# Alternating transposes and dense products one by one on TensorE in a recommender kernel

**Trace summary.** One profiled execution on the slowest core, in us unless ns is written; L12 is line 12 of the kernel. 1 busy time (PEld: TensorE's weight loads), 2 busy tenths in 40 slices (PEclk: granted clock), 3 DMA queues, 4 the chain that ended last, 5 costly groups with the idle time before them and its releaser, 6 DMA issues.

```text
span 392.5 us, 7784 instructions
## 1 busy us (share of the span) xinstructions
PE 370.1 (94%) x2446; PEld 287.1 (73%) x2446; DVE 327.6 (83%) x581; ACT 248.6 (63%) x710; POOL 270.0 (69%) x284
## 2 busy tenths in 40 slices
PE   0698999999999999999999999998999999999997
PEld 0476687777777777787778778776777777687754
DVE  4788787788887788888789898999989999998673
ACT  4666665766766757656767567666666676576523
POOL 5887887876877577788758875878887687851000
PEclk9999999999999999999999999999999999999999
DMA  7676865765766466666655664666656577760000
GB/s 229 190 244 187 260 180 162 207 180 158 188 171 166 139 176 168 199 166 156 176 150 159 169 198 113 165 164 188 162 156 203 121 160 163 151 98 0 1 2 0
DMA packets 22542, 61.04 MB, mean 156 GB/s; under 512 B 4816, under 2 KB 5198, under 8 KB 22520
## 3 DMA queue, kind: packets, MB, share of 16 engines
q0 software_dynamic: 13312, 44.42, 44.0%
q1 hardware_dynamic: 8796, 15.33, 13.2%
q10 hardware_dynamic: 412, 1.07, 0.9%
HBM read 59.98 MB, written 0.83 MB: 155 GB/s over the span
## 4 chain that ended last, share of the span: by engine, by line
PE 80%; POOL 7%; issue 6%; DVE 3%; DMA 2%; ACT 1%; DVEq 0%
PE acc L675 18%; PE acc L676 18%; PE acc L677 17%; PE tps L661 17%; PE rps L650 9%; POOL gath L320 6%; DMA gath<-table,idx 1%; POOL wlo L306 1%; PE rps L716 1%; DVE xlo L540 1%; DVE stats L596 1%; DMA kept<-xs 1%; PE tps L725 0%; DVE prod L515 0%; DVE prod L512 0%
## 5 line engine op out<-in xcount | busy, mean ns | idle before, releaser
L320 POOL DMA_INDIRECT gath<-table,idx x208 | 206.0, 990 | 64.4 <-issue 54.2
L410 ACT CAST xhi<-tps 128x512 fp32r<-128x512 f32 (+1 forms) x170 | 99.1, 584 | 112.5 <-PE tps L661 111.9
L675 PE MATMUL acc<-xhi,whi 128*128 128x512 f32 (+1 forms) x340 | 148.3, 436 | 0.9 <-DVE xlo L540 0.9
L531 DVE SCALAR_TENSOR_TENSOR x<-rps,gath 128x512 f32<-128x512 f32 (+3 forms) x208 | 118.5, 585 | 27.9 <-PE rps L650 21.3
L540 DVE TENSOR_TENSOR xlo<-tps,xhi 128x512 fp32r<-128x512 f32 (+1 forms) x170 | 116.4, 685 | 22.2 <-ACT xhi L410 21.3
L676 PE MATMUL acc<-xlo,whi 128*128 128x512 f32 (+1 forms) x340 | 134.0, 394 | 0.0
L677 PE MATMUL acc<-xhi,wlo 128*128 128x512 f32 (+1 forms) x340 | 133.5, 393 | 0.0
L661 PE MATMUL tps<-ident,x 128*128 128x128 f32 x680 | 104.3, 276 | 4.4 <-DVE xlo L540 4.3
L650 PEld LDWEIGHTS rps<-dense,xd 126*128 126x128 bf16 x680 | 39.4, 99 | 58.2 <-issue 52.6
L650 PE MATMUL rps<-dense,xd 126*128 (+1 forms) x680 | 68.2, 223 | 14.0 <-DVE xd L467 10.4
L661 PEld LDWEIGHTS tps<-ident,x 128*128 128x128 f32 x680 | 72.2, 142 | 5.9 <-issue 5.5
(11 more groups left out here) (59 smaller groups left out, 102.0 us busy)
## 6 DMA issues: line engine op xcount, KB each, us to landing
wraw<-w1t SPq DMA_DIRECT2D x43, 256.0 KB, 2.6
gath<-table,idx POOLq DMA_INDIRECT x208, 3.7
dense<-parts SPq DMA_DIRECT2D x27, 84.0 KB
parts<-dense SPq DMA_DIRECT2D x1, 803.9 KB, 6.2
dense<-d ACTq DMA_DIRECT2D x1, 535.9 KB, 5.0
kept<-d ACTq DMA_DIRECT2D x1, 504.0 KB
kept<-x SPq DMA_DIRECT2D x1, 504.0 KB
dense<-parts SPq DMA_DIRECT2D x3, 47.9 KB
```

The lines of the kernel that those rows point to most:

```text
L320: nc.gpsimd.indirect_dma_start(gath[:, f % NA, t, :], None, table, bass.IndirectOffsetOnAxis(ap=idx[:, f, t:t + 1], axis=0)).then_inc(gath ...
L410: nc.scalar.copy(xhi[0:w, u % NXT, :], tps[u % 2][0:w, :]).then_inc(hi_done, 1)
L531: last = nc.vector.scalar_tensor_tensor(out=x[:, u % NX, :, o:o + n], in0=rps[u % 2][:, :, o:o + n], scalar=0.0, in1=gath[:, f % NA, g * H ...
L675: nc.tensor.matmul(acc[t][g][:], hi, xhi[0:w, j % NXT, :], start=(kt == 0), stop=False)
```

**Timings so far.**

| the profiled execution | |
|---|---|
| span | 392.5 us |
| median of the timed runs | 392.63 us |
| TensorE matmuls busy | 370.1 us (94%) |
| TensorE weight loads busy | 287.1 us (73%) |
| VectorE busy | 327.6 us (83%), 92.21 us of the 100 us from 200 to 300 us |
| ScalarE, GpSimd busy | 248.6 us (63%), 270.0 us (69%) |
| chain that ended last, share of TensorE | 80% |
| dense product L650: matmul, weight load, mean of one | 223 ns, 99 ns (98 ns from 100 to 300 us) |
| transpose L661: matmul, weight load, mean of one | 276 ns, 142 ns (141 ns from 100 to 300 us) |
| layer 1 L675: matmul, weight load, mean of one | 436 ns, 190 ns |
| one unit's dense products and transposes, single records | dense 222 ns mean, transposes 272 to 279 ns |
| granted TensorE clock, mean | 0.998 |

**Reference program.**

```python
E = emb_tables[:, X, :]
A = jnp.transpose(E, (1, 0, 2, 3))
P = A * jnp.swapaxes(A, 1, 2)
fm2 = jnp.einsum('bijd,ij->b', P, mask)[:, None]
dnn = A.reshape(A.shape[0], DNN_IN)                       # 1024 x 10816
dnn = dnn + jax.nn.relu(X_dense @ dense_W.T + dense_b)
h = jax.nn.relu(_bn(dnn @ W1.T + b1, g1, beta1))          # 256 wide
h = jax.nn.relu(_bn(h @ W2.T + b2, g2, beta2))
out = h @ Wout.T + bout
return jax.nn.sigmoid(fm1 + fm2 + out)
```

**Change tried.** Within a step, TensorE's instructions change their order: transpose 0, dense product 0, transpose 1, dense product 1 and so on, where four dense products and then four transposes stood. Each wait stands ahead of the first transpose or the first dense product of its unit, and each signal stands behind the last, as before. Layer 1 follows, unchanged; so do the other engines.

```diff
-            def dense_products(base, j):
+            def dense_product(base, j, q):
                 kt, g = unit(j)
                 w = width(kt)
-                if j in SPLIT_WAITS:
-                    pe.wait_ge(split_done, SPLIT_WAITS[j])
-                if kt >= D_FIRST // P and j % (2 * D_PIECE // P) == 0:
-                    pe.wait_ge(dense_in, ...)
-                if j >= 2:
-                    pe.wait_ge(x_done, base + (j - 1))
+                if q == 0:
+                    (the same three waits)
                 cols = ...
-                for q in range(HALF):
-                    t = g * HALF + q
-                    last = nc.tensor.matmul(rps[j % 2][:, q, 0:w], xd[0:SPLIT_K, t * P:(t + 1) * P],
-                                            dense[0:SPLIT_K, cols], start=True, stop=True)
-                last.then_inc(r_done, 1)
+                t = g * HALF + q
+                ins = nc.tensor.matmul(rps[j % 2][:, q, 0:w], xd[0:SPLIT_K, t * P:(t + 1) * P],
+                                       dense[0:SPLIT_K, cols], start=True, stop=True)
+                if q == HALF - 1:
+                    ins.then_inc(r_done, 1)
-            def transposes(base, j):
+            def transpose(base, j, q):
                 w = width(unit(j)[0])
-                pe.wait_ge(x_done, base + (j + 1))
-                if j >= 2:
-                    pe.wait_ge(lo_done, base + (j - 1))
-                for q in range(HALF):
-                    last = nc.tensor.transpose(tps[j % 2][0:w, q * P:(q + 1) * P], x[:, j % NX, q, 0:w], ident[:])
-                last.then_inc(t_done, 1)
+                if q == 0:
+                    (the same two waits)
+                ins = nc.tensor.transpose(tps[j % 2][0:w, q * P:(q + 1) * P], x[:, j % NX, q, 0:w], ident[:])
+                if q == HALF - 1:
+                    ins.then_inc(t_done, 1)
             def step(base, j):
-                if j + R_AHEAD < NU:
-                    dense_products(base, j + R_AHEAD)
-                if 0 <= j + T_AHEAD < NU:
-                    transposes(base, j + T_AHEAD)
+                for q in range(HALF):
+                    if 0 <= j + T_AHEAD < NU:
+                        transpose(base, j + T_AHEAD, q)
+                    if j + R_AHEAD < NU:
+                        dense_product(base, j + R_AHEAD, q)
                 if j >= EARLY:
                     layer1(base, j)
```

More of the change, by code:

```diff
@@ L630, in stay_warm @@
                     nc.tensor.matmul(tps[1][:], xd[0:SPLIT_K, 0:P], xd[0:SPLIT_K, 0:HB], start=True, stop=True)
-            def dense_products(base, j):
+            def dense_product(base, j, q):
                 kt, g = unit(j)
                 w = width(kt)
-                if j in SPLIT_WAITS:
-                    pe.wait_ge(split_done, SPLIT_WAITS[j])
-                if kt >= D_FIRST // P and j % (2 * D_PIECE // P) == 0:
-                    pe.wait_ge(dense_in, base * (16 * PARTS // TURN) + 16 * PARTS * (kt // (D_PIECE // P)))
-                if j >= 2:
-                    pe.wait_ge(x_done, base + (j - 1))
-                cols = slice(kt * P, kt * P + w) if isinstance(base, int) else bass.ds(base * (P // 2) + kt * P, P)
-                for q in range(HALF):
-                    t = g * HALF + q
-                    last = nc.tensor.matmul(rps[j % 2][:, q, 0:w], xd[0:SPLIT_K, t * P:(t + 1) * P],
-                                            dense[0:SPLIT_K, cols], start=True, stop=True)
-                last.then_inc(r_done, 1)
@@ L654, in transposes @@
-            def transposes(base, j):
-                w = width(unit(j)[0])
-                pe.wait_ge(x_done, base + (j + 1))
-                if j >= 2:
-                    pe.wait_ge(lo_done, base + (j - 1))
-                for q in range(HALF):
-                    last = nc.tensor.transpose(tps[j % 2][0:w, q * P:(q + 1) * P], x[:, j % NX, q, 0:w], ident[:])
-                last.then_inc(t_done, 1)
+                if q == 0:
+                    if j in SPLIT_WAITS:
+                        pe.wait_ge(split_done, SPLIT_WAITS[j])
+                    if kt >= D_FIRST // P and j % (2 * D_PIECE // P) == 0:
+                        pe.wait_ge(dense_in, base * (16 * PARTS // TURN) + 16 * PARTS * (kt // (D_PIECE // P)))
+                    if j >= 2:
+                        pe.wait_ge(x_done, base + (j - 1))
@@ new lines, in dense_product @@
+                cols = slice(kt * P, kt * P + w) if isinstance(base, int) else bass.ds(base * (P // 2) + kt * P, P)
+                t = g * HALF + q
[4 more added lines that the diff above has]
+            def transpose(base, j, q):
+                w = width(unit(j)[0])
+                if q == 0:
+                    pe.wait_ge(x_done, base + (j + 1))
+                    if j >= 2:
+                        pe.wait_ge(lo_done, base + (j - 1))
+                ins = nc.tensor.transpose(tps[j % 2][0:w, q * P:(q + 1) * P], x[:, j % NX, q, 0:w], ident[:])
+                if q == HALF - 1:
+                    ins.then_inc(t_done, 1)
```

**Effect.** New time over old: 1.0236, so slower.

The changed kernel takes 402.16 us (median of 4 runs, 400.89 to 402.99) against 392.26 us before: 9.9 us or 2.4% slower, ratio 1.0236 with a 95% interval of 1.0193 to 1.0279. The profiled execution has a span of 401.2 us, 8.7 us more than before.

The account below looks back on a forecast made before the run. TensorE was taken to set the pace, with VectorE hardly holding it up. From 392.26 us, 5 us saved on first transposes less 1 us given back for VectorE led to a predicted 388.5 us, range 384.5 to 399 us.

Parts of the forecast that it names:

- What a transpose costs: Inside a unit, four transposes take 0.36 us from start to start, 0.09 each, against 0.06 per dense product.
- a weight load that arrives too late: Per transpose: the extra 0.03 us is its fp32 tile load (141 ns, bf16 98), hidden only behind one short matmul.
- The load of layer 1: At layer 1's start: its first load is exposed behind a dense product as behind a transpose, so no change.
- the forecast gain of 5 us: TensorE, whole run: 0.03 us saved a unit over about 168 units.
- The first transpose behind layer 1: At the unit's first transpose: it hides its load under layer 1's 512-column product, saving 0.03 us a unit.
- Transposes 2 to 4 keep their cost: Among the short products: each follows a dense product streaming just as many columns, so it keeps its 0.03 us.
- switching kinds is cheap: Between bf16 and fp32 matmuls: they already alternate at the kernel's end, three loads in 0.25 us.
- The stall that was feared: Each transpose-to-dense step drains the array: 4 x 0.05 x 168 adds 34 us, about 427 us; slower by over 1%: 0.19.
- VectorE's later start: Dense products finish about 0.33 us later in the unit; VectorE, over 90% busy from 200 us on, gives back 1 us.

**Why the prediction was wrong.**

**The main cause.** The kernel became 2.4% slower, 9.9 us, chiefly because a dense product and no longer a transpose stands last ahead of layer 1, the long products of 512 columns. In every order tried, layer 1's first weight load began when the last short product started, and it took about 0.11 us. The transpose that stood there before streamed 109 ns, all of it under that load and so at no cost; the dense product that stands there now uses only 56 ns of the same 0.11 us, and the transpose has to be paid elsewhere: 53 ns a unit. With that place alone changed (four transposes, then four dense products, no alternation) the kernel took 398.9 us against 392.4: 6.4 us. From the last short product to the second layer-1 product it is 343 to 347 ns whether a 56 ns or a 109 ns product stands there.

The alternation is the smaller part. By itself, with a transpose kept last, it cost 5.0 us (397.4 us); added to the changed place, the 3.5 us between 6.4 and 9.9. A unit grew by 70 ns: the distances among the eight short products grew from 568 to 605 ns with the place alone changed and to 628 ns with the alternation too, and the other 11 ns lie in layer 1's later distances, where the cause is open.

**What a transpose costs.** The prediction read 0.36 us for four transposes, from the first one's start to layer 1's, as 0.09 each, and took the 0.03 us above a dense product's 0.06 for a weight load that arrives too late. That was the step that failed, on both counts. Only three of the four distances in the 0.36 us were those of a transpose, 109 to 116 ns; the fourth, 28 ns, led to a layer-1 product that was started early and then waited for its load, as its record of 0.48 us beside 0.39 us for its neighbours shows. And the 109 ns are no late load: in the changed kernel the first transpose's load begins 0.23 us ahead of it (201.99 against 202.22 us), and it still takes 108 ns to the next start, that of a dense product, whose own load fits into the 56 ns between two dense products. An average over a group hid a cost that lay in the next group.

**The load of layer 1.** From 0.09 us a transpose, the prediction went on that "the first layer-1 load is exposed behind a dense product as it was behind a transpose". It is not: 109 - 56 = 53 ns more are exposed. With these 53 ns lost and the 14 ns that the next paragraph finds saved, the forecast gain of 5 us becomes a loss of 39 ns a unit, 6.5 us over 167 units; 6.4 us were measured with the place alone changed.

**The first transpose behind layer 1.** The forecast was 0.03 us saved a unit, because the first transpose would hide its load under a product of 512 columns. The direction was right: its load now starts 0.23 us ahead of it, and the start-to-start distances of the first transpose and the first dense product fell from 116 and 66 ns to 108 and 60. That is 14 ns, half of the forecast, and far smaller than what was lost.

**Transposes 2 to 4 keep their cost, and switching kinds is cheap.** The prediction said both, and it is nearly so. In alternation, a transpose takes 113 to 115 ns and not 109, a dense product 60 and not 56. Seven such changes instead of one make the run of short products 21 ns longer with a transpose last (589 against 568 ns), about 3.5 us over 167 units: cheap by the piece, not by the sum. The change of buffer is not what costs it, since two buffers written in turn by dense products alone show 56 ns. The stall that was feared as the way to a slower kernel, 0.05 us for each step from a transpose to a dense product and 427 us in all, does not appear: that step takes 113 ns, where one from transpose to transpose takes 109.

**VectorE's later start.** One us was set aside for it, because the dense products would finish 0.33 us later in the unit. They finish some 0.44 us later, but TensorE waited less for VectorE and not more, 5.1 us against 8.8: a longer unit leaves VectorE more room (it was busy for 83.6 of the 100 us from 200 to 300 us, before for 92.2). This is the likeliest reason why 70 ns a unit over 167 units, 11.7 us, became 9.9 us; it was not tried apart.

**What stays open.** In every other order that keeps layer 1's six products together, their five later distances add up to 9 to 20 ns more than before (1147 ns before, 1158 in the changed kernel), with the same instructions. That is 11 of the 70 ns here, and about half of what the alternation costs alone. No run isolates its cause.

**What to carry to other kernels.**

Where short products precede a long one whose weight load takes longer than the shortest of them, try last the short product that streams longest: here it was free under that load, and the cheap one gained nothing there. Read what a group of instructions costs from each distance between starts, and look at the first record of the next group before dividing a sum by a count: a start that comes early and a record that is 0.09 us too long are the group's last member, hidden. When a reorder changes two things at once (here who alternates and who stands last), run each alone.

**What the runs showed of the hardware.**

- A transposed 128x128 fp32 tile took 109 ns from start to start, a bf16 product with as many columns 56 ns. Their records (276 and 223 ns) are far longer than these distances, because they overlap, and differ by the same 53 ns.
- The load of a bf16 dense product did not begin under a layer-1 product (it started with its own matmul, the loader idle for 0.15 us before), while the fp32 load of a transpose began 0.23 us ahead of its matmul in the same place (201.99 against 202.22 us). Three dense products a unit, each placed between two layer-1 products, took some 20 ns more apiece than a short product elsewhere ahead of layer 1; that the late load is the reason was not tried apart.
- Alternating between two result buffers cost nothing (56 ns), alternating between a bf16 product and an fp32 transpose 4 to 7 ns at each change (a dense product 60 ns and not 56, a transpose 113 to 116 and not 109).
- In six orders layer 1's first fp32 load began with the last short product, and it was 343 to 347 ns from that product to the second layer-1 product, whether the short one streamed 56 or 109 ns.
